# Two-byte expert matrices written by casting transfers from DRAM to DRAM

## The edit

A chunk of w2 goes from DRAM to DRAM in one casting transfer issued by GpSimd; the on-chip buffers and SyncE's stores are gone. A cast waits for the transfer of the chunk four before it, where it waited for the store of the chunk two before it. SyncE waits for the last four copies ahead of the experts' loads, and no longer ahead of the loads for the output projection.

```diff
-SLOTS = [("d_hs", 4), ("d_w", 6), ("d_bl", 2), ("d_bs", 2), ...
+SLOTS = [("d_hs", 4), ("d_w", 6), ("d_bs", 4), ...
-    g.d["bnc"] = [ar.alloc(f"bnc{i}", 2048, U) for i in range(2)]
...
 def sp_out(g, Y):
     Y.wait_ge(g.pe_V.sem, g.pe_V.at(NU - 1, 1))
-    for i in range(2):
-        Y.wait_ge(g.d_bs[i].sem, g.d_bs[i].at(NPC - 2 + i))
...
 def sp_moe(g, Y):
-    for i in range(2):
-        Y.wait_ge(g.d_bs[i].sem, g.d_bs[i].at(NPC - 2 + i))
+    for i in range(4):
+        Y.wait_ge(g.d_bs[i].sem, g.d_bs[i].at(NPC - 4 + i))
...
 def pool_cast(g, P, x):
-    if x >= 2:
-        P.wait_ge(g.d_bs[x % 2].sem, g.d_bs[x % 2].at(x - 2))
-    P.dma_start(out=g.bnc[x % 2], in_=chunk_of(g.w2, x)).then_inc(g.d_bl[x % 2].sem, g.d_bl[x % 2].up(x))
+    if x >= 4:
+        P.wait_ge(g.d_bs[x % 4].sem, g.d_bs[x % 4].at(x - 4))
+    P.dma_start(out=chunk_of(g.w216, x), in_=chunk_of(g.w2, x)).then_inc(g.d_bs[x % 4].sem, g.d_bs[x % 4].up(x))
...
 def sp_program(g, Y):
-    for x in range(NPC):
-        Y.wait_ge(g.d_bl[x % 2].sem, g.d_bl[x % 2].at(x))
-        Y.dma_start(out=chunk_of(g.w216, x), in_=g.bnc[x % 2]).then_inc(g.d_bs[x % 2].sem, g.d_bs[x % 2].up(x))
```

More of the change, by code:

```diff
@@ L88 @@
 ]
-SLOTS = [("d_hs", 4), ("d_w", 6), ("d_bl", 2), ("d_bs", 2), ("d_res", 6), ("d_x1b", 4), ("d_x1f", 6), ("d_w1", 6),
+SLOTS = [("d_hs", 4), ("d_w", 6), ("d_bs", 4), ("d_res", 6), ("d_x1b", 4), ("d_x1f", 6), ("d_w1", 6),
          ("d_ga", 4), ("d_w2", 6), ("d_e0", 3), ("d_sc", 4), ("d_fl", 8)]
```

## The computation

```
x = layernorm(x + attn(x))            # attn: gated delta rule + EMA, 4 heads
x = layernorm(x + moe(x))             # 8 experts, each takes its 512 best tokens
# attn: q,k,v = silu(causal_conv(hs @ Wq.T)), ...; chunked delta rule; EMA of v;
#       mix of both, RMS norm, @ Wo.T
# moe:  probs = softmax(x @ choice_w.T); G, I = top_k(probs per expert, 512)
#       h = silu(x[I] @ w1[e]); out[I] += G * (h @ w2[e])
```

## Where the time went without the edit

| | |
|---|---|
| time, median of 3 | 1127.25 us |
| profiled execution (slowest core, core 4) | 1126.6 us |
| other cores, profiled | 1103.9 to 1125.8 us |
| busy PE / DVE / ACT / POOL | 87% / 45% / 47% / 28% |
| core 4, 45 to 460 us: PE busy | 387.87 of 415 us |
| the same stretch: POOL busy, DMA share | 156.30 us, 0.77 |

### One profiled run, no edit

One profiled execution on the slowest core, in us unless ns is written; L12 is line 12 of the kernel. 1 busy time (PEld: TensorE's weight loads), 2 busy tenths in 40 slices (PEclk: granted clock), 3 DMA queues, 4 the chain that ended last, 5 costly groups with the idle time before them and its releaser, 6 DMA issues.

```text
span 1126.6 us, 20991 instructions; the slowest of 8 cores (1103.9 to 1126.6 us)
## 1 busy us (share of the span) xinstructions
PE 976.1 (87%) x6351; PEld 524.2 (47%) x6471; DVE 503.8 (45%) x1186; ACT 529.0 (47%) x877; POOL 314.7 (28%) x419
## 2 busy tenths in 40 slices
PE   3988979899989999989702899999999999999981
PEld 1455545556555656545402344444444444444430
DVE  3456656667666667776657222120202020202362
ACT  2566657666656766778844312222221212131351
POOL 1123334444544432222101232031303021231134
PEclk9999999999999999999955899999999999999996
DMA  9986988976887775336785999999898989893894
GB/s 249 170 158 138 158 179 168 180 178 151 155 183 168 156 160 138 123 124 235 250 291 216 276 163 208 218 213 213 172 227 159 231 153 240 145 296 94 291 347 163
DMA packets 48602, 217.95 MB, mean 193 GB/s; under 512 B 6133, under 2 KB 6133, under 8 KB 39152
## 3 DMA queue, kind: packets, MB, share of 16 engines
q0 software_dynamic: 23728, 101.46, 50.8%
q1 hardware_dynamic: 24768, 115.15, 29.5%
HBM read 219.50 MB, written 67.11 MB: 254 GB/s over the span
## 4 chain that ended last, share of the span: by engine, by line
PE 64%; DMA 17%; issue 6%; DVE 5%; POOL 3%; ACT 3%; SPq 1%; DVEq 0%; POOLq 0%; ACTq 0%; another core or an unknown queue 0%
PE ps L1390 17%; PE ps L1414 17%; PE ps L516 9%; DMA w<-AR 6%; DMA AR<-w 5%; PE ps L561 3%; PE ps L1026 3%; DMA AR<-accd 2%; PE ps L593 2%; PE ps L796 1%; PE ps L786 1%; DMA AR<-wkT 1%; PE ps L1336 1%; DMA AR<-hsT 1%; DVE AR L1232 1%
## 5 line engine op out<-in xcount | busy, mean ns | idle before, releaser
L1390 PE MATMUL ps<-AR 128*128 128x512 bf16 x1000 | 226.4, 382 | 13.0 <-ACT AR L1488 11.6
L1414 PE MATMUL ps<-AR 128*128 128x512 bf16 x969 | 216.6, 379 | 1.2
L516 PE MATMUL ps<-AR 128*128 128x512 bf16 x753 | 180.2, 382 | 1.3 <-issue 0.4
L1390 PEld LDWEIGHTS ps<-AR 128*128 128x128 bf16 x1024 | 93.3, 98 | 121.3 <-issue 15.8
L1524 ACT ACTIVATE AR<-ps 128x512 bf16<-128x512 f32 x128 | 76.1, 597 | 155.5 <-PE ps L1390 153.2
L1414 PEld LDWEIGHTS ps<-AR 128*128 128x128 bf16 x992 | 95.7, 98 | 111.3
L1488 ACT ACTIVATE AR<-ps 128x1024 bf16<-128x1024 bf16 x32 | 32.7, 1023 | 188.7 <-PE ps L1336 188.5
L516 PEld LDWEIGHTS ps<-AR 128*128 128x128 bf16 x768 | 71.8, 98 | 72.8 <-issue 2.8
L1454 DVE TENSOR_SCALAR AR<-ps,gcol 128x512 f32<-128x512 f32 x48 | 33.8, 746 | 144.7 <-PE ps L1414 144.7
L1567 POOL DMA_INDIRECT accd<-AR,idxc x24 | 38.1, 1586 | 152.6 <-DVE AR L1454 104.0
L550 DVE CAST AR<-ps 128x512 bf16<-128x512 f32 x96 | 65.8, 686 | 30.6 <-PE ps L516 30.3
(11 more groups left out here) (184 smaller groups left out, 1511.8 us busy)
## 6 DMA issues: line engine op xcount, KB each, us to landing
AR<-w POOLq DMA_DIRECT2D x56, 512.0 KB, 7.4
w<-AR SPq DMA_DIRECT2D x56, 512.0 KB, 4.2
AR<-w POOLq DMA_DIRECT2D x28, 1024.0 KB, 19.4
AR<-w SPq DMA_DIRECT2D x28, 1024.0 KB
AR<-w SPq DMA_DIRECT2D x8, 2048.0 KB, 16.0
AR<-hs SPq DMA_DIRECT2D x16, 512.0 KB, 4.9
accd<-AR SPq DMA_DIRECT2D x16, 512.0 KB, 3.4
AR<-accd SPq DMA_DIRECT2D x16, 512.0 KB, 11.1
```

The source lines that it names most:

```text
L516: mm = T.matmul(ps[:, 0:512], w[:, kk, 128 * (i % 2):128 * (i % 2 + 1)], g.hs_fm[b][:, 512 * kk:512 * (kk + 1)], start=(kk == 0), stop=(kk ...
L1390: mm = T.matmul(ps[:, 0:512], w1[:, kk, 128 * (m % 4):128 * (m % 4 + 1)], xe[:, KTOP * kk:KTOP * (kk + 1)], start=(kk == 0), stop=(kk == 7))
L1414: mm = T.matmul(pss[nh][:, 0:512], g.h_fm[kk][:, 128 * tm:128 * (tm + 1)], w2[:, kk % 4, 512 * nh:512 * (nh + 1)], start=(kk == 0), stop=( ...
```

## A guess before measuring

TensorE, busy 387.87 of 415 us where the change acts, left at most about 27 us to win. Taking back 9 to 10 of its 12.2 us of waits, 1127 minus 9 gave 1118 us, range 1109 to 1132.

## Timing with the edit

New time over old: 0.9866, so faster.

The kernel takes 1112.36 us (median of 4, 1110.66 to 1114.32) against 1128.35 us for the kernel before beside it: ratio 0.9866, 95% interval 0.9844 to 0.9889: 16 us less by the medians, 15 by the ratio. The profiled execution took 1112.35 us; its cores span 1100.9 to 1110.4 us, where those of before spanned 1103.9 to 1126.6 us.

A forecast was written before the change was run, and what follows sets the result against it.

The forecast's parts named there:

- TensorE waits 12.2 us for VectorE's first step because the columns come late: Start of units: late columns hold VectorE 17.1 us in 7 waits, and TensorE in turn 12.2 us in 4.
- A transfer may take about 28 us before GpSimd waits, so the 88.2 us nearly go: GpSimd's w2 casts: one in about 7 us, four under way; its 88.2 us of waiting for stores should nearly go.
- even twice as slow: GpSimd's casts: a direct transfer twice as slow as the 7.4 us cast into the chip still fits the 28 us.
- counter-case: DRAM-to-DRAM casts above 28 us: GpSimd waits longer, columns and weights come late, about 1145 us; slower by over 0.3%: 0.18.
- Of 12.2 us I take back 9 to 10: TensorE's waits for VectorE's first step: 9 to 10 of 12.2 us won back; 9 us taken off the kernel time.
- columns late for another cause: VectorE's columns: a few come late for another cause, so only 9 to 10 of TensorE's 12.2 us return.
- round trip: One w2 chunk before the change: 7.4 us of cast and 4.2 us of store, with two buffers.

## Afterwards

### Why the prediction was right

Main cause: GpSimd no longer stands still in front of its casts. In the kernel before it waited 71 to 93 us a core for the store of an earlier chunk from its on-chip buffer, the columns that VectorE needs at the head of a unit came late by that, and TensorE stood 3.2 to 12.2 us, with its clock down behind the long waits. After the change GpSimd's wait and TensorE's are zero on all eight cores, VectorE's is 1.9 us where it was 17.1, and the expert stage of the core that was slowest before begins 17.3 us earlier (623.5 to 606.2 us).

- **"TensorE waits 12.2 us for VectorE's first step because the columns come late": right.** In the trace before, the core that waited 3.2 us began its expert stage at 609.2 us and the one that waited 12.2 us at 623.5 us; of the six between all but one follow that order. With the on-chip buffers kept, three instead of two, a core that waited 3.7 us began at 609.6 us and one that waited 12.4 us at 623.4 us, with the same bytes moved. The wait is not all: after the change, with no such wait, the cores still differ by 5.3 us (603.7 to 609.0).
- **"A transfer may take about 28 us before GpSimd waits, so the 88.2 us nearly go": right.** Direct transfers took 11.3 us in the median and at most 22.7 us on the slowest core. The reserve was smaller than "even twice as slow" sounds: with the removed stores put back as pure traffic a transfer took 24.5 us, less than 28, and yet GpSimd waited 33 to 114 us a core with four under way, and the kernel took 1145.88 us. The 28 us take the casts as evenly spaced, one in 7 us; the trace has them in pairs some 1.5 us apart. The prediction's counter-case, transfers above 28 us and a time of about 1145 us, did not come; that the put-back stores gave nearly its time is chance, since their transfers were shorter and their loads for the output projection late as well (6.6 us of TensorE on the slowest core).
- **"Of 12.2 us I take back 9 to 10": mis-sized, the gain was 15 to 16 us and not 9.** All 12.2 us came back, with them the 2 to 3 us that the forecast left out for columns late for another cause, and the term for the clock was missing. On the core that was slowest before, behind waits of 5.48, 2.06 and 4.53 us, the granted clock fell to 0.66, 0.73 and 0.69 in stretches of 5 us, that is partly to 1.2 GHz, which adds up to 5.1 us: 12.2 + 5.1 = 17.3, by which that core's expert stage began earlier (some 0.4 us of the 5.1 fell within a wait and cost nothing). The Trainium skill, "TensorE: Matmul & The Clock Gate", section "What's actually happening", says that the default state of the array's clock is the low one and activity releases it; the dips behind the waits agree, and so does the clock of 1.00 from 150 to 450 us once the waits are gone. A short wait does not always bring a dip: one of 2.24 us on another core had none.
- **What the prediction did not see: why the waits were there.** It took the round trip, 7.4 us of cast and 4.2 us of store over two buffers, as even. On the slowest core the three costly waits of TensorE, at 161, 221 and 332 us, begin 35 to 39 us behind weight loads that GpSimd issues, the 2 MB Wo load at 123 us and a head's three loads at 187 and 297 us. The Wo load was issued between a cast and its store, and the store took 19.52 us instead of 4.2. That the loads are the cause is read from the order in the trace; moving them was not tried. A direct transfer issued ahead of that load landed in 9.0 us, and those behind it (15.5 to 20.1 us) are covered by four under way. With two direct transfers under way the kernel took 1118.19 us, over half of the gain; with three on-chip buffers instead of two, casts and stores kept, 1124.38 us, and there the wait of 11.8 us behind the load stayed. The Trainium skill, "DMA: Bandwidth & Descriptors", section "Queues, rings and completion order", says that a DMA engine takes its queue rows in turn, a packet at a time. A store that lands late beside a load in another queue agrees; that it took 19.52 us does not follow from the rule.
- **Less traffic by itself is not the main cause.** DRAM's bytes are the same before and after, 219.50 MB read and 67.11 MB written; what went is 29 MB written into on-chip buffers and read back. The direct transfers hold the DMA engines longer than the casts did: on the slowest cores GpSimd's queue takes 56.6% of 1110.4 us where it took 50.8% of 1126.6 (628 against 572 us of 16 engines), SyncE's 262 where it took 332, so 14 us are saved in sum. And the time moves with the wait while the bytes stay: with two direct transfers under way the ratio to the kernel before is 0.9924, with four 0.9866; with the stores put back (29 MB to DRAM that neither kernel writes) and four under way the kernel took 1145.88 us, and 1167.59 us when a cast also had to wait for the put-back store two before it. What the traffic costs apart from waits is less sure. With 48 of the 56 stores put back and eight transfers under way, the five cores without a wait at GpSimd began the expert stage at 607.0 to 608.6 us, against 603.7 to 609.0 for the changed kernel, some 2 us later in the mean; but these are five cores of one execution of 1121.06 us, where this kernel's median was 1130.15. Nor can the two be parted wholly: with the stores put back and four under way the transfers were slow enough for GpSimd to wait again.
- **A rival that the traces settle:** SyncE also lost its wait ahead of the loads for the output projection. That is worth nothing on the core that was slowest before: its lead is 16.8 us at that projection's first matmul (466.1 to 449.3 us) and 16.7 us at the start of its last (555.5 to 538.8).

Open: the expert stage itself was 466.7 us long on core 4 before and 466.9 after, but on core 2 it was 478.9 us before, with a granted clock of 0.98 from 640 to 1000 us, and 466.8 after. One trace of each does not tell whether the change has a part in that. And the kernel with put-back stores and eight under way had a median of 1130.15 us, as slow as the kernel before, while its trace, of an execution of 1121.06 us, shows few waits; what the others waited for was not seen.

### What to carry to other kernels

An engine at 28% busy can set the pace: follow its waits to whom it keeps waiting, here GpSimd's wait for a store, then a 128 x 4 column that all the rest needs. Where a transfer has two hops, ask what large load can be queued between them; one hop, issued ahead of the load, is not held up by it, and the number under way should cover the longest landing in a burst (22.7 us on the slowest core here), not the median. When waits of TensorE go, count the clock behind them too: on the slowest core here three waits, 12.1 us together, each brought another 1.7 us of missing clock.

### What the runs showed of the hardware

- A casting transfer of 1 MB to 512 KB from DRAM to DRAM lands in 9.2 to 11.3 us (medians of the eight cores) with up to four under way and in 9.2 to 10.2 us with two; the cast into the chip took 7.3 to 7.5 us.
- Direct transfers and stores from the chip hinder each other when many are under way. With up to four transfers and two stores at a time a transfer took 24.5 us and a store 15.0 us on the slowest core, at a DMA share of 1.06 in 45 to 460 us; with the same bytes and a cast waiting for the store two before it, 9.2 and 4.5 us.
- After a busy stretch a wait of TensorE of 2.06 us was followed by a dip of the granted clock to 0.73 in the next 5 us; a wait of 2.24 us on another core was followed by none. The missing clock was 1.7 us for the wait of 2.06 us and 1.7 us for one of 5.48 us on the same core.
